# Maxima of two heads on half arrays of TensorE in the first attention of a fused four-block kernel

**Trace summary.** The page is one execution under the profiler, slowest core; times in us unless marked ns, Lnnn a source line. Parts: engine busy times, 40 slices in busy tenths (PEclk is TensorE's granted clock), DMA queues, the critical chain, the costliest instruction groups (busy, mean ns, idle before and its releaser), DMA issues. The chain is left out here.

```text
span 3630.7 us, 52188 instructions
## 1 busy us (share of the span) xinstructions
PE 3202.5 (88%) x18048; PEld 1973.5 (54%) x18048; DVE 2445.3 (67%) x4613; ACT 1847.3 (51%) x3942; POOL 1410.3 (39%) x968
## 2 busy tenths in 40 slices
PE   8499999979999799899999899798388888887867
PEld 5244444346666555566666555333255555555756
DVE  8488887657777622277777332498599999997623
ACT  2177776846666421166666211365377777774100
POOL 4201111132222211132222211243599999996522
PEclk9699999989999899999999999899699999999888
DMA  5945666110020043000200121343525151512874
GB/s 171 157 58 89 85 91 125 34 35 23 23 65 23 26 156 97 26 23 23 65 23 19 55 70 47 97 159 141 222 77 204 58 204 58 203 58 73 280 232 153
DMA packets 276034, 347.27 MB, mean 96 GB/s; under 512 B 70619, under 2 KB 207817, under 8 KB 275132
## 3 DMA queue, kind: packets, MB, share of 16 engines
q1 hardware_dynamic: 261860, 308.29, 30.7%
q10 hardware_dynamic: 9432, 23.35, 2.0%
q0 software_dynamic: 4480, 12.30, 0.9%
HBM read 227.72 MB, written 112.80 MB: 94 GB/s over the span
## 5 line engine op out<-in xcount | busy, mean ns | idle before, releaser
L2373 POOL TENSOR_TENSOR H_feed<-H_ndu,H_bs 128x1024 f32<-128x1024 f32 x256 | 595.2, 2369 | 6.6 <-DMA H_cs<-between_bc 4.0
L888 ACT ACTIVATE B_probs<-B_p_exp,B_key_bias 128x512 f32<-128x512 f32 (+3 forms) x768 | 394.7, 582 | 168.0 <-PE B_p_exp L950 137.1
L779 DVE TENSOR_REDUCE B_part_max<-B_p_max 128x1 f32<-128x512 f32 (+3 forms) x768 | 374.7, 546 | 86.8 <-PE B_p_max L914 84.2
L1298 ACT ACTIVATE D_probs<-D_scores,D_neg,D_rq 128x256 f32<-128x256 f32 x512 | 282.9, 574 | 255.5 <-DVE D_neg L1219 255.5
L2344 ACT ACTIVATE H_decay<-H_ndt,H_rate 128x1024 f32<-128x1024 f32 x256 | 287.8, 1125 | 197.5 <-DVE H_turning L2426 102.9
L1658 PE MATMUL E_p_ag<-E_hT,FA_w 128*128 128x512 f32 x640 | 283.6, 603 | 1.9 <-ACT E_hT L1614 1.9
L911 PE MATMUL B_p_max<-B_k,B_q 100*128 100x512 bf16 (+3 forms) x768 | 257.4, 341 | 30.4 <-DMA B_q<-in_q_rows 20.8
L947 PE MATMUL B_p_exp<-B_q,B_k 100*128 100x512 bf16 (+3 forms) x768 | 250.8, 330 | 27.6 <-DMA B_q<-B_shift_rows 20.9
L2426 DVE TENSOR_TENSOR_SCAN H_turning<-H_decay,H_feed 128x1024 f32<-128x1024 f32 x112 | 253.5, 2274 | 24.2 <-POOL H_feed L2373 21.6
L2477 PEld LDWEIGHTS H_p_y<-H_minus,H_sT 128*128 128x128 f32 x1792 | 225.1, 200 | 75.6 <-ACT H_sT L2329 55.9
L2477 PE MATMUL H_p_y<-H_minus,H_sT 128*128 128x128 f32 x1792 | 233.7, 287 | 35.7 <-ACT H_sT L2329 35.7
(11 more groups left out here) (275 smaller groups left out, 6794.0 us busy)
## 6 DMA issues: line engine op xcount, KB each, us to landing
H_bs<-between_bc SPq DMA_DIRECT2D x64, 512.0 KB, 7.7
H_cs<-between_bc SPq DMA_DIRECT2D x36, 512.0 KB, 8.4
B_q<-between_q_parts SPq DMA_DIRECT2D x90, 128.0 KB
B_k<-between_k_parts SPq DMA_DIRECT2D x90, 128.0 KB
between_slots_x<-E_clear ACTq DMA_DIRECT2D x4, 2570.0 KB, 18.7
I_xe<-between_slots_x ACTq DMA_DIRECT2D x32, 257.0 KB, 3.0
LA_base<-between_z SPq DMA_DIRECT2D x64, 128.0 KB, 2.1
between_z<-D_z SPq DMA_DIRECT2D x64, 128.0 KB
```

The costliest lines, as they stand in the source:

```text
L779: nc.vector.reduce_max(part_max[:, g % 2, kc, qb, h:h + 1], p_max[:, use % 3, 0:keys], AX.X).then_inc(maxed, 1)
L888: nc.scalar.activation(probs[:, x % PROBS, skip:512], p_exp[:, n % SCORES, skip:512], ACT.Exp, bias=key_bias[:, g % SETS, kb - 4 * Q + 4, ...
L1298: last = nc.scalar.activation(probs[:, place[m], :, :].rearrange("p a b -> p (a b)"), scores[:, place[m], :, :].rearrange("p a b -> p (a b ...
L2373: nc.gpsimd.tensor_tensor(feed[:, n % AHEAD, :], ndu[:, g % 2, :], bs[:, s, :], ALU.mult).then_inc(fed, 1)
```

**Starting point.**

| | us |
|---|---|
| time, median of 3 | 3619.47 |
| profiled execution, its own time | 3632.49 |
| its span | 3630.7 |
| maxima reductions, 768 on VectorE: busy, mean | 374.7, 0.546 |
| their first and last start | 130.9, 696.4 |
| maxima score products, 768 on TensorE: busy, mean | 257.4, 0.341 |
| exponentials, 768 on ScalarE: busy, mean | 394.7, 0.582 |
| score products for the exponentials, 768: busy, mean | 250.8, 0.330 |
| their wait for the first shift rows | 20.9 |

**Reference program.**

```python
# x: 4 sequences x 1024 tokens x 256, 16 heads of 16
qkv = layernorm(x) @ W_attn + b_attn
att = q @ k.T / sqrt(16)
att = att + (tril(j - i) + causal) * slope[head]     # causal: -inf for j > i
y = softmax(att) @ v
x = x + y @ W_proj + b_proj
```

**Patch.**

- The first phase stores the parts of each 128 rows in an order by head (12 stores a chunk instead of 6).
- The loads put heads 0 and 1 of a group in rows 0 to 99, heads 2 and 3 in rows 16 to 115, with 16 rows of zeros below them.
- The maxima use three of the six products, 52 rows, at row 0 or 64. Two heads run side by side on the two halves of the array, into two banks. A unit fills two banks (1024 values a partition); there are 18 units a group instead of 48, in two buffers of two banks. Masks are now laid first, 512 columns wide.
- TensorE issues the four score products of a step in a row, then the units beside it, then the weighing. The accumulator is one bank instead of two.
- ScalarE issues the DMA of the first group's shift rows; before, SyncE did, after the loads of groups 1 and 2.

```diff
             def store(c):
-                        row = seq * DIM + part * SEQS * DIM
-                        sp.dma_start(T[name][row:row + DIM, at:at + CHUNK].rearrange("(m p) t -> p m t", p=P),
-                                     parts[:, u, part, 2 * n:2 * n + 2, :]).then_inc(qk_stored[u], 16)
+                        kept = 2 - part if n else part
+                        for m in range(KD):
+                            row = (seq * KD + m) * 3 * P
+                            rows = T[name][row:row + 3 * P, at:at + CHUNK].rearrange("(h n d) t -> n h d t", n=3, d=HD)
+                            sp.dma_start(rows[kept], parts[:, u, part, 2 * n + m, :]).then_inc(qk_stored[u], 16)
...
-        max_units = [(qb, kc, h) for qb in range(QB) for kc in range(1 + qb // 4) for h in range(GH)]
+        FIRST_BANK, LAST_BANK = [(1, 0, 1), (3, 0, 3)], [(5, 4, 1), (7, 4, 3)]
+        def off(qb, pair):
+            return [(qb, 0, 4)], SLOTS_M * position[qb] + 4, pair
+        early_off = [(FIRST_BANK, 8, pair) for pair in range(2)]
+        late_off = ([off(qb, pair) for qb in range(4, QB) for pair in range(2)]
+                    + [([(2, 0, 2), (6, 4, 2)], SLOTS_M * position[2] + 7, pair) for pair in range(2)]
+                    + [(LAST_BANK, SLOTS_M * position[5] + 8, pair) for pair in range(2)])
+        max_units = [(1, 3), early_off[0], (2, 0), early_off[1], late_off[0], (6, 5), (7, 4), *late_off[1:]]
-        LEAD, TURN = 16, 36
+        LEAD, TURN = 7, 32
-        KR = 100
+        MAIN = 3 * HD + 4
+        BESIDE = [0, 2, 3, 4, 5, 7, 9, 11, 13, 15, 16, 17, 18]
+        main_rows = [slice(0, MAIN), slice(64, 64 + MAIN)]
+        all_rows = [slice(0, 6 * HD + 4), slice(0, 64 + MAIN)]
...
-        p_max = a.ps("p_max", [P, 3, 512])
+        p_max = a.ps("p_max", [P, 2, 2, 512])
-        p_acc = a.ps("p_acc", [P, 2, 512])
+        p_acc = a.ps("p_acc", [P, 512])
...
             load_first()
             load(1)
             load(2)
-            put_shift(0)
...
         def _(dve):
+            nc.vector.memset(q[0:HD, :, 2:4, :], 0.0).then_inc(cleared[0], 1)
...
             def maxima(n):
-                nc.vector.reduce_max(part_max[:, g % 2, kc, qb, h:h + 1], p_max[:, use % 3, 0:keys],
-                                     AX.X).then_inc(maxed, 1)
+                    nc.vector.tensor_reduce(part_max[:, g % 2, heads::2, at_slot:at_slot + 4],
+                                            pair.rearrange("p s (b n) -> p s b n", b=4), AX.X, ALU.max
+                                            ).then_inc(maxed, 1)
...
         def _(act):
                     nc.scalar.copy(shift_rows[:, g % 2, at, :], p_exp[:, n % SCORES, :]).then_inc(exped, 1)
+                    if g == 0 and at == 1:
+                        act.wait_ge(exped, turned[0] + 1)
+                        move_shift(act, 0)
...
             def score(n):
-                reached(pe, maxed, use - 2)
-                last = nc.tensor.matmul(p_max[:, use % 3, 0:keys], q[0:KR, u, h, qb * P:(qb + 1) * P],
-                                        k[0:KR, u, h, 512 * kc:512 * kc + keys], start=True, stop=not own)
+                reached(pe, maxed, use - 1)
+                if len(max_units[at]) == 2:
+                    for side in range(2):
+                        nc.tensor.matmul(pair[:, side, :].rearrange("p (b n) -> p b n", b=4), ident_b[:, :],
+                                         future_b[:, 0:1, :].broadcast_to([P, 4, P]), start=True, stop=False)
+                    segments = [(qb, qb, 1, (2 * h + b) * P, h, False) for h in range(2) for b, qb in enumerate(max_units[at])]
+                else:
+                    runs, _, heads = max_units[at]
+                    starts = accumulate((count for _, _, count in runs), initial=0)
+                    segments = [(qb, kb, count, to * P, heads, True) for (qb, kb, count), to in zip(runs, starts)]
+                for qb, kb, count, to, h, alone in segments:
+                    for side in range(2):
+                        rows = main_rows[side]
+                        last = nc.tensor.matmul(pair[:, side, to:to + count * P], q[rows, u, 2 * side + h, qb * P:(qb + 1) * P],
+                                                k[rows, u, 2 * side + h, kb * P:(kb + count) * P], start=alone, stop=alone or (h, qb) == (1, max_units[at][1]),
+                                                tile_position=(64 * side, 0))
                 last.then_inc(scored, 1)
...
             def weigh(g, step):
                 if kb == 0:
-                    reached(pe, taken, 2 * g + Q - 1)
+                    reached(pe, taken, 2 * g + Q)
...
                 score_T(n, g, at)
-                if at % GH == GH - 2 and (g or at >= GH):
-                    back = STEPS * g + at // GH - 1
-                    weigh(back // STEPS, back % STEPS)
-                for m in beside(g, at):
-                    score(m)
-                if (g, at) in added_at:
-                    project(added_at[g, at])
+                if at % GH < GH - 1:
+                    continue
+                step = at // GH
+                for m in beside(g, step):
+                    score(m)
+                if g or step:
+                    back = STEPS * g + step - 1
+                    weigh(back // STEPS, back % STEPS)
+                if (g, step) in added_at:
+                    project(added_at[g, step])
```

More of the change, by code:

```diff
@@ L423, in _ @@
                 project_v(c)
+QB_ORDER = [1, 3, 2, 6, 5, 7, 0, 4]
 def attention_tables():
@@ L467, in phase_attention @@
         NG = SEQS * GROUPS
-        max_units = [(qb, kc, h) for qb in range(QB) for kc in range(1 + qb // 4) for h in range(GH)]
+        position = [QB_ORDER.index(qb) for qb in range(QB)]
+        FIRST_BANK, LAST_BANK = [(1, 0, 1), (3, 0, 3)], [(5, 4, 1), (7, 4, 3)]
+        SLOTS_M, DIAGONAL = 9, 3
+        def off(qb, pair):
[5 more added lines that the diff above has]
+        max_units = [(1, 3), early_off[0], (2, 0), early_off[1], late_off[0], (6, 5), (7, 4), *late_off[1:]]
+        EARLY = 4
         exp_units = [(Q, kb, h) for Q in range(2) for kb in range(4 * Q + 4) for h in range(GH)]
@@ L472, in phase_attention @@
         FIRST = 4
-        LEAD, TURN = 16, 36
+        LEAD, TURN = 7, 32
         SCORES, PROBS = 3, 12
         SETS = 4
-        KR = 100
+        MAIN = 3 * HD + 4
+        BESIDE = [0, 2, 3, 4, 5, 7, 9, 11, 13, 15, 16, 17, 18]
+        main_rows = [slice(0, MAIN), slice(64, 64 + MAIN)]
+        all_rows = [slice(0, 6 * HD + 4), slice(0, 64 + MAIN)]
+        shift_at = [3 * HD, 64 + 3 * HD]
+        part_row = [[HD * n + (4 if n >= 3 else 0) for n in range(6)], [64, 64 + HD, 64 + 2 * HD, HD, 2 * HD, 3 * HD]]
+        Q_PARTS, K_PARTS = [(0, 1, 0), (1, 2, 0), (3, 3, 0)], [(0, 2, 1), (2, 1, 2), (3, 3, 0)]
         stream = [("turn", 0, 0), ("turn", 0, 1)]
@@ L485, in phase_attention @@
         turned = {g: n for n, (kind, g, half) in enumerate(stream) if kind == "turn" and half == 1}
-        GROUP_OF = {0: (3, 38), 1: (3, 43), 2: (4, 34), 3: (4, 40)}
-        added_at = {(4 * i + back, e): (i, j) for i in range(SEQS) for j, (back, e) in GROUP_OF.items()
+        GROUP_OF = {0: (3, 9), 1: (3, 10), 2: (4, 8), 3: (4, 10)}
+        added_at = {(4 * i + back, step): (i, j) for i in range(SEQS) for j, (back, step) in GROUP_OF.items()
                     if 4 * i + back < NG}
-        normal_at = {(g, e + 3): unit for (g, e), unit in added_at.items()}
+        normal_at = {(g, step + 1): unit for (g, step), unit in added_at.items()}
         tail_units = [(SEQS - 1, 2), (SEQS - 1, 3)]
@@ L500, in phase_attention @@
         key_bias = a.sb("key_bias", [P, SETS, 8, GH])
-        part_max = a.sb("part_max", [P, 2, 2, QB, GH])
-        row_max = a.sb("row_max", [P, QB * GH])
-        minus_max = a.sb("minus_max", [P, QB, GH])
+        part_max = a.sb("part_max", [P, 2, GH, QB * SLOTS_M])
+        row_max = a.sb("row_max", [P, GH * QB])
+        minus_max = a.sb("minus_max", [P, GH, QB])
         shift = a.sb("shift", [P, 2, QB, P], BF16)
@@ L552, in phase_attention @@
         second_half = a.sem("second_half")
-        LOADED = 16 * 17
+        LOADED = 16 * 19
         block = ctx.enter_context(nc.Block())
@@ L562, in loaded_by, with load_parts, load_rows, move_shift @@
             return LOADED * (g // SETS) + (LOADED if g % SETS else 48)
[L564 to L575, removed]
+        def load_parts(eng, x, u, name, g, parts, cols, sem):
+            for side in range(2):
+                at = (g * GH + 2 * side) * 3 * HD
+                heads = T[name][at:at + 6 * HD, cols].rearrange("(h r) t -> r h t", h=2)
+                for n, count, part in parts:
+                    row = part_row[side][n]
+                    eng.dma_start(x[row:row + HD * count, u, 2 * side:2 * side + 2, cols],
+                                  heads[HD * part:HD * (part + count), :, :]).then_inc(sem, 16)
+        def load_rows(eng, x, u, src, sem):
+            for side in range(2):
```

(121 more changed lines are left out.)

25 lines of the change are left out of this document (14 added, 11 removed).

**Predicted.** The prediction took TensorE to set the pace of the first attention. From 3619.5 us, +30 for 15 groups and -13 for the start gave 3636 us, range 3592 to 3675.

**Outcome.** The kernel now needs 1.4% more time.

The kernel became slower: 3672.14 us (median of 4 runs, 3671.41 to 3673.25) against 3620.93 us before (median of 4, 3614.95 to 3624.1). The ratio is 1.0137, with a 95% interval of 1.0122 to 1.0152, so 51 us were lost. The profiled execution after has a span of 3669.6 us, 38.9 more than the one before. That one was itself 12 us above the median of its kernel; one group in it took 47.09 us at a granted clock of 0.93, where its counterpart four groups earlier took 40.13 at 1.00. TensorE stood idle for 5.2 us in it before a projection, with no wait on record, so the cause stays open.

What follows compares the result with a forecast made beforehand.

Steps and rivals of the forecast that it cites:

- The fourth product waits for the first exponential: First attention, score products: TensorE loses about 0.42 us in each of 12 steps, 5 us a group.
- Half arrays save 3 us a group: First attention, maxima products: halving some 7.7 us a group was possible; small pieces hardly overlap, so 3 us was taken.
- The attention's groups cost 2 us more each: First attention: the terms gave +2.5 us a group; +2 was taken, or +30 over 15 groups.
- one half microsecond a group for the single accumulator and the two maxima buffers: First attention: one accumulator bank and two maxima buffers add perhaps 0.5 us around each group's two transposes.
- Twice as many stores in the first phase give back about 4 us: First phase: the doubled stores cost about 4 us of what the start gains.
- The first shift rows land near 162 us, 15 us earlier: Start of the attention: issued from ScalarE's own queue, the rows land near 162 us, 15 us less.
- The start as a whole: Kernel start: 15 us less by shift rows, 2 by fewer reductions, about 4 given back by stores: -13 us.
- The strongest way to the other side: First attention: the fourth product's wait falls into idle time, 1 us a group gained, 3590 us; no separate chance given.
- the prediction had 3 us: First attention, VectorE: 18 instructions instead of 48 for as many elements save about 3 us, off the path.

**Why the prediction was right in direction and too small in size.**

The forecast was 3636 us, 16.5 more than before; 3672.14 were measured, 51 more. The direction and the wait in the groups were right. What failed is the start of the kernel, above all the price of the first phase's new stores.

The main cause of the slowdown is TensorE's new order: four score products in a row on three PSUM banks. The fourth takes the bank of the first, and ScalarE has not read it yet. With the weighing alone put back between the third and the fourth product, the kernel took 3641.99 us instead of 3672.14: 30 of the 51 us. The wait on exponentials fell from 11.2 to 0.8 us in four groups, and the mean granted clock from 200 to 735 us rose from 0.97 to 0.99, which is at most some 10 of the 30 us (an estimate from these two means). With the new order alone put into the kernel before, the time rose from 3619.31 to 3751.16 us, with the same wait in 44 of 48 steps and a second one of its kind on the maxima banks.

Point by point:

- **The fourth product waits for the first exponential, 0.42 us in each of 12 steps.** The wait is right: the trace after shows 0.38 us in a step, 4.6 us a group. But it is not what the group gets back without it. With the weighing put back between third and fourth product, four groups fell from 147.36 to 139.70 us, 1.9 us a group.
- **Half arrays save 3 us a group, because small pieces hardly overlap.** Right in size: maxima products and masks held TensorE for some 40.8 us in four groups before and 29.9 after, 2.7 us less a group, where half of the columns would be 3.8. Of the reason, a part: eight products of 128 columns took 0.32 us in pairs, weights included, where eight alone would take 0.48 at 0.06 each. The Trainium skill, TensorEngine Tiling (Array Packing), Key Properties, says that tiles can load weights and multiply in parallel; the trace agrees, with 0.08 us for a pair.
- **The attention's groups cost 2 us more each, 30 us in all.** The sum is right: four groups took 147.36 us against 137.92, or 2.4 us a group. That it came out so near is in part luck. The sum had one half microsecond a group for the single accumulator and the two maxima buffers. With the wait on the exponentials gone, TensorE waited 6.0 us in four groups for VectorE, against 1.4 before the change. From the first exponential to the last, the stretch grew by 31 us in the traces, or 38 without the 7 us by which one group of the trace before was disturbed.
- **Twice as many stores in the first phase give back about 4 us.** This step failed. The count was priced, and rightly: twelve stores in the old layout moved the end of the phase by 3.6 us. The layout was put at nothing, without a reason. The phase ended 17.6 us later, so 14 us are left for storing by head. The chain is this: the activations of chunk c+2 reuse the buffer of chunk c and wait for its last store, and that store landed later. These waits grew from 36.2 to 60.5 us, and the last activation of the phase started 10.6 us later; the stores behind it add the rest. With a third of the stores issued from a second queue, the phase ended only 2.1 us earlier, and SyncE's eight stores took as long to issue as twelve had, so the limit lies behind its queue. Where the stores of q and k run alone, the DMA engines moved 181 GB/s at a share of 0.54, against 262 GB/s at 0.79 for as many stores by plain rows. What explains this was not tried in a run of its own. The Trainium skill, DMA: Bandwidth & Descriptors, "Why a DMA increments its semaphore by 16 and not by 1", says that a DMA is spread over the largest number of engines, at most 16, that divides the slowest dimension of both sides. The stores by head have 8 heads as their slowest dimension in memory. By that rule they would run on 8 of the 16 engines, and the share of 0.54 agrees with it.
- **The first shift rows land near 162 us, 15 us earlier.** The mechanism was there, its size too large. ScalarE issued them at once, but they needed 10.6 us from then to the product, and the whole wait fell by 9.5 us. In the kernel before, this edit alone shortened the wait by 5.6 us and gave no measurable gain (ratio 0.9995, 0.9983 to 1.0007). That the rows leave early but still share the DMA engines with the loads of two groups fits this, and was not tested by itself. The Trainium skill, DMA: Bandwidth & Descriptors, "Issuing engines are not separate DMA queues", says of DMAs from different issuing engines that they interleave on the same 16, and a second issuing engine saves only the time of issuing; this run, which gained nothing, and the stores from two queues, which gained 4 us, agree.
- **The start as a whole, forecast at -13 us, came out at +7.3 us:** 17.6 later, 10.3 won back by shorter waits and fewer reductions. This is 20 of the 35 us between the forecast of +17 and the measured +51. The groups give 8 more (38 instead of 30), and some 6 us are not located in the traces, since the profiled execution before stood 12 us above its median and only 7 of these are found in one group.

The strongest way to the other side was that the fourth product's wait would fall into idle time that the shorter maxima leave anyway. It happened in part: of 4.6 us of this wait in a group, only 1.9 came back when it was taken out, so by this estimate 2.7 us stood where TensorE would have waited for something else. It did not turn the sign. The time given for that way is out by its own terms, too: 3619.5 less 15 and 13 is 3591.5, not 3590.

Not explained to the end is why the kernel with the order repaired is still 23 us behind the kernel before, with 2.7 us less of maxima products in each group. Its first exponential product comes 5 us later. Its four-group stretch is 1.8 us longer, or 7 us in all. From the start of its last exponential to the end it takes 4.6 us more in its trace (2900.1 against 2895.5), where nothing was changed. The rest is not located. In its 512-wide steps ScalarE is busy 2.44 of 2.63 us, and in four groups TensorE waits 6.0 us for VectorE, 2.1 of them for the single accumulator. Whether a second accumulator bank would pay was not tried: maxima, scores and accumulator fill eight banks in both kernels.

**What to carry to other kernels.**

When a ring of n buffers feeds a slower engine, do not issue more than n products in a row: put other work where the next product would meet its bank's reader. Count this before counting the columns saved, since a saving on the full engine is lost at once when its order makes it wait once a step. And do not count a wait as won back in full when it goes: here 0.38 us a step of it went, and 0.16 us a step was gained, as other waits stood behind it. And when a layout is changed for the reader's sake, price the writer's transfers from the trace too, by rate and not by number.

**What the runs showed of the hardware that was not expected.**

- Stores of 128 rows of 1 KB took 0.57 us to issue by head and 0.45 us in plain row order, and moved data at 181 GB/s with a DMA share of 0.54 and at 262 GB/s with 0.79.
- Pairs of 128-column products on half arrays cost 0.08 us a pair, 0.32 us for four pairs with their weight loads.
- Of the stores issued from two queues at once, those of k cost more each (medians of 1.07 and 0.72 us instead of 0.57), and those of q did not (0.59).
- Reducing 1024 values from two banks in one instruction took 1.21 us, against 0.68 us for 512 values from one: VectorE's busy time in a group fell only from 26.92 to 25.16 us, where the prediction had 3 us.
